# A graph-attention edge stream with its weighted sums one step earlier in the software pipeline

### Which function is being tuned?

```python
z = h @ W_func.T
concat_z = jnp.concatenate([z[edge_src], z[edge_dst], w], axis=-1)
e = leaky_relu(concat_z @ W_att.T)[:, 0]
m = segment_max(e, edge_dst)
e_exp = jnp.exp(e - m[edge_dst])
alpha = e_exp / segment_sum(e_exp, edge_dst)[edge_dst]
agg = segment_sum(alpha[:, None] * z[edge_src], edge_dst)
h_new = h + relu(h @ W_self.T + agg)          # nodes with edges
x = x + h_new
x = x + moe(layernorm(x))                     # router, top 2 of 8 experts
```

### What does the change do?

TensorE's `weighted` goes from lag 8, second in its list, to lag 7, behind the node stages and `runs_T`. VectorE's `add_sums` goes from lag 9 to lag 8 and keeps its place, ahead of `spread_rest`, whose lag stays 7. Every tile stage and the routing (`SETTLED + n`) get a lag smaller by one on all engines. The range of steps in which TensorE runs filler matmuls ends one index earlier. The work itself is unchanged.

```diff
-BUSY_FROM, BUSY_TO = GROUPS - SETTLED - 7, GROUPS - SETTLED + 2
+BUSY_FROM, BUSY_TO = GROUPS - SETTLED - 7, GROUPS - SETTLED + 1
...
-                                                 (SETTLED + 13, tiled(node_load))])
+                                                 (SETTLED + 12, tiled(node_load))])
...
-                run(pe, GROUPS, AHEAD, PEEL, [(4, score_rows_of), (8, weighted), (6, mirror_back),
-                                              (SETTLED + 11, tiled(share_behind)), (SETTLED + 13, tiled(node_parts)),
-                                              (SETTLED + 19, tiled(hn2_T)), (SETTLED + 21, tiled(logits_of)),
-                                              (5, runs_T), (SETTLED + 22, route), (0, later_scores)])
+                run(pe, GROUPS, AHEAD, PEEL, [(4, score_rows_of), (6, mirror_back),
+                                              (SETTLED + 10, tiled(share_behind)), (SETTLED + 12, tiled(node_parts)),
+                                              (SETTLED + 18, tiled(hn2_T)), (SETTLED + 20, tiled(logits_of)),
+                                              (5, runs_T), (7, weighted), (SETTLED + 21, route), (0, later_scores)])
...
-                run(dve, GROUPS, AHEAD, PEEL, [(5, runs), (7, largest), (0, plus_s1), (7, shifted_down), (9, add_sums),
-                                               (0, s2_at), (SETTLED + 9, tiled(settled_den)),
+                run(dve, GROUPS, AHEAD, PEEL, [(5, runs), (7, largest), (0, plus_s1), (7, shifted_down), (8, add_sums),
+                                               (0, s2_at), (SETTLED + 8, tiled(settled_den)),
```

More of the change, by code:

```diff
@@ L1112, in in_order @@
                 run(act, GROUPS, AHEAD, PEEL, [(7, exps), (7, spread), (6, back_copy), (6, distance), (0, later_scores),
[L1113 to L1117, removed]
+                                               (SETTLED + 11, tiled(aggT_copy)), (SETTLED + 9, tiled(share_of)),
+                                               (SETTLED + 9, tiled(idle_of)), (SETTLED + 15, tiled(std2)),
+                                               (SETTLED + 14, tiled(x2_store)), (SETTLED + 17, tiled(hn_second)),
+                                               (SETTLED + 19, tiled(hn2T_copy)), (SETTLED + 18, tiled(hn2_store)),
+                                               (SETTLED + 21, route)])
                 exp_of(len(ROUTES) - 1)
@@ L2056, in settled_den @@
                     den_of(j, k, r)
-                run(dve, GROUPS, AHEAD, PEEL, [(5, runs), (7, largest), (0, plus_s1), (7, shifted_down), (9, add_sums),
-                                               (0, s2_at), (SETTLED + 9, tiled(settled_den)),
[L2060 to L2065, removed]
+                run(dve, GROUPS, AHEAD, PEEL, [(5, runs), (7, largest), (0, plus_s1), (7, shifted_down), (8, add_sums),
+                                               (0, s2_at), (SETTLED + 8, tiled(settled_den)),
+                                               (SETTLED + 13, tiled(where_edge)), (0, s2_sum),
+                                               (SETTLED + 12, tiled(x_plus_hn)), (SETTLED + 13, tiled(residual)),
+                                               (0, plus_s2), (SETTLED + 14, tiled(stats2)), (SETTLED + 16, tiled(inv_std2)),
+                                               (0, leaky), (SETTLED + 14, tiled(mean_var2)),
+                                               (SETTLED + 16, tiled(neg_mean2)), (SETTLED + 21, tiled(logit_copy)),
+                                               (7, spread_rest), (0, later_scores), (SETTLED + 21, route)])
                 v.memset(tick[:, :], 0.0).then_inc(stream_over, 1)
```

### What does the profiler show before the change?

One profiled execution on the slowest core, in us unless ns is written; L12 is line 12 of the kernel. 1 busy time (PEld: TensorE's weight loads), 2 busy tenths in 40 slices (PEclk: granted clock), 3 DMA queues, 4 the chain that ended last, 5 costly groups with the idle time before them and its releaser, 6 DMA issues.

```text
span 1020.6 us, 19177 instructions
## 1 busy us (share of the span) xinstructions
PE 836.9 (82%) x4449; PEld 684.9 (67%) x4450; DVE 626.5 (61%) x2247; ACT 454.2 (45%) x1047; POOL 588.5 (58%) x554
## 2 busy tenths in 40 slices
PE   7665969757766766777578978999999999999995
PEld 3313445545655655656456756999999999999994
DVE  6444655557666677856667859646566565656553
ACT  5232433654565456546645852343434343443331
POOL 1477777777777777777777002645365453645332
PEclk9787979877888888788879978999999999999998
DMA  7986756564554545454555135444443522222221
GB/s 255 292 283 193 240 158 197 140 215 134 149 143 132 153 133 142 133 148 135 144 147 136 57 103 164 114 110 84 86 95 67 128 39 42 42 38 40 37 42 21
DMA packets 81429, 130.43 MB, mean 128 GB/s; under 512 B 21388, under 2 KB 56721, under 8 KB 80865
## 3 DMA queue, kind: packets, MB, share of 16 engines
q0 software_dynamic: 30720, 69.90, 28.9%
q1 hardware_dynamic: 43433, 53.17, 16.9%
q10 hardware_dynamic: 7200, 6.56, 1.9%
HBM read 111.71 MB, written 17.86 MB: 127 GB/s over the span
## 4 chain that ended last, share of the span: by engine, by line
PE 59%; DVE 13%; DMA 9%; POOL 7%; issue 7%; DVEq 2%; ACT 1%; POOLq 0%; ACTq 0%; SPq 0%
PE bank L1531 20%; PE bank L1467 12%; PE bank L1577 8%; POOL early L862 7%; DMA early<-ztab,early 7%; PE bank L1565 3%; PE bank L1428 3%; PE bank L1584 3%; DVE acc L2047 2%; PE bank L1334 2%; PE bank L1337 2%; PE bank L1298 1%; PE bank L1214 1%; DVE early L1991 1%; DVE W L2024 1%
## 5 line engine op out<-in xcount | busy, mean ns | idle before, releaser
L862 POOL DMA_INDIRECT early<-ztab,early x416 | 398.2, 957 | 159.0 <-issue 122.8
L1531 PE MATMUL bank<-split_w,operands 128*128 x1344 | 246.8, 327 | 1.3 <-DVE operands L2189 1.2
L1467 PE MATMUL bank<-early,W 128*128 128x258 f32 x832 | 232.2, 431 | 6.3 <-DVE W L2024 5.9
L1531 PEld LDWEIGHTS bank<-split_w,operands 128*128 128x128 f32 x1344 | 210.1, 189 | 5.3 <-issue 3.3
L1467 PEld LDWEIGHTS bank<-early,W 128*128 128x128 f32 x832 | 171.0, 215 | 54.8 <-issue 24.5
L928 POOL DMA_INDIRECT xg<-ttab,slot_rows x56 | 58.4, 1043 | 218.7 <-DVE late L2230 148.6
L1109 ACT ACTIVATE W<-early 128x128 f32<-128x128 f32 x208 | 91.0, 484 | 120.9 <-PE bank L1467 117.1
L1428 PE MATMUL bank<-ident,early 128*16 128x128 f32 x104 | 24.1, 379 | 127.1 <-DVE early L2007 127.0
L921 POOL DMA_INDIRECT out_rows<-late,slot_rows x56 | 90.7, 1619 | 41.4 <-DVE late L2230 16.5
L1189 ACT ACTIVATE late<-bank 128x384 f32<-128x384 f32 x56 | 27.3, 488 | 171.8 <-PE bank L1531 166.1
L1428 PEld LDWEIGHTS bank<-ident,early 128*16 128x16 f32 x104 | 10.4, 120 | 138.9 <-DVE early L2007 135.7
(11 more groups left out here) (257 smaller groups left out, 1378.4 us busy)
## 6 DMA issues: line engine op xcount, KB each, us to landing
W<-in_wt SPq DMA_DIRECT2D x26, 512.0 KB, 5.5
W<-in_experts SPq DMA_DIRECT2D x40, 266.5 KB, 2.8
early<-ztab,early POOLq DMA_INDIRECT x416, 2.8
W<-in_experts SPq DMA_DIRECT2D x3, 2132.0 KB, 9.4
early<-in_x SPq DMA_DIRECT2D x26, 128.0 KB, 2.1
early<-ztab SPq DMA_DIRECT2D x25, 128.0 KB
early<-in_xt SPq DMA_DIRECT2D x25, 128.0 KB
out_rows<-early ACTq DMA_DIRECT2D x25, 128.0 KB, 2.0
```

The source lines that it names most:

```text
L862: nc.gpsimd.indirect_dma_start(out=zg[:, k * KG + c, :], out_offset=None, in_=ztab, in_offset=bass.IndirectOffsetOnAxis(ap=src_here[:, k / ...
L1467: last = mm(ps[2 + k // 2 % 2][:, 0:ZR], prob_hot[:, k % 3, c * P:(c + 1) * P], zg[:, k * KG + c, :], start=(k % 2 == 0 and c == 0), stop= ...
L1531: last = mm(bank[:, 0:n], x[:, (k % 2 * KC + c) * P:(k % 2 * KC + c + 1) * P], split_w[:, bass.ds(at + (part + w + c * H), n)], start=(i = ...
```

### How long did it take before?

| what | value |
|---|---|
| median of three runs | 1024.45 us (1023.59 to 1024.88) |
| the profiled execution: its own time, its span | 1022.46 us, 1020.6 us |
| granted TensorE clock, mean | 0.908 of full speed |
| busy in 200 to 300 us (edge stream) | PE 69.37, DVE 61.65, ACT 52.41, POOL 75.65 us; clock 0.80 |
| busy in 600 to 1020 us (rest, mostly experts) | PE 398.32, DVE 246.63, ACT 154.97, POOL 187.44 us; clock 0.98 |
| one weighted-sum matmul (L1467), x832 | mean 431 ns |
| one accumulator addition (L2047), x104 | mean 481 ns |
| one VectorE spread operation (L2024), x208 | mean 360 ns |

### What was expected?

The prediction took GpSimd's issue of gathers to bound the edge stream. Its terms, +1.7 +0.4 -0.8 -0.4 and about +1.6 for lateness, gave +2.5 us, 1027.0 us, within 1021.5 to 1036 us.

### Did it help?

Slower: a run takes 2.0% more time than it did.

The kernel after the change takes 1045.58 us (median of 4 runs, 1041.18 to 1046.38), against 1024.02 us before (4 runs, 1023.55 to 1024.88). The ratio is 1.0202, with a 95% interval of 1.0179 to 1.0225: slower by 21.6 us. The profiled execution took 1045.56 us and has a span of 1043.7 us, at a mean granted TensorE clock of 0.909 of full speed (0.908 before).

The account below looks back on a forecast made before the run.

Parts of the forecast that it names:

- the turn-taking: TensorE and VectorE in the edge stream: addition waits for a sum startable only after VectorE's previous step, next spread behind it.
- the end of the stream: Last four sums: third waits for two additions and a spread, +1.7 us; transpose +0.4; routing work leaving, -0.8.
- Gathers as the bound of the stream before: Edge stream: GpSimd's issue of gathers sets the pace; freeing slots sooner returns at most 3.7 us, probably about none.
- the way to a faster end: TensorE's idle stretch ahead of score rows fills, clock stays up, stream end gains 3 us: 1021.5 us; faster 0.22.
- New waits of 2 to 3 us in four steps: VectorE in the edge stream: additions waiting for sums add 2 to 3 us of waits in every four steps.
- Waits for gathers swallow most of the new ones in the stream: VectorE's 2.7 us gather waits per four steps absorb most; routing steps may not, 1 to 3 us late, about +1.6.
- Skipped empty steps save nothing: Behind the last addition: the smaller lags skip empty steps and save nothing but one pair of fillers, 0.4 us.
- a pair of fillers: Behind the last addition: one pair of TensorE filler matmuls saved, -0.4 us.

### Why was the prediction wrong: right direction, one of two mechanisms, a size far too small?

The forecast was slower by 2.5 us, to 1027.0 us, within 1021.5 to 1036 us; the kernel took 1045.58 us, slower by 21.6 us (ratio 1.0202, 1.0179 to 1.0225).

**The main cause.** VectorE's addition now stands one step sooner and ahead of the spread of its step. It waits for a sum that TensorE can start only after VectorE's previous spread, and the next spread waits behind it, so the two engines take turns. In addition, once in four steps, the node matmuls and router logits, also one step sooner, stand on TensorE between the score-row transposes and that sum. VectorE waited 91.4 us for sums instead of 9.7. With only the additions' lag put back to 9 the kernel took 1022.79 us (ratio 0.9999): without the earlier additions nothing is lost. With the sums moved and the additions ahead of the spread but the stages unmoved, it took 1029.06 us (1.0054). With everything as changed but the node matmuls and logits put behind the sum, it took 1028.41 us (1.0058). So some 6 us are the turn-taking alone, and the other 15 or 16 us (1.0202 less 1.0054 to 1.0058) come from having the node matmuls and logits inside the turn.

**The step that failed.** The prediction named the turn-taking and came to 2.5 us in all. It put the stages' shift at nothing: it named the node matmuls only among the last sums of the kernel before and gave no price to their new place ahead of a sum that VectorE waits for. That omitted term is the larger part of the loss. The term for the end of the stream was also too small for the turn-taking by itself. The paragraphs below take the steps one by one.

**Gathers as the bound of the stream before: right.** I said that earlier slots can return 3.7 us at most. Moving the sums alone gave 1023.09 us, ratio 1.0008, nothing measurable, with GpSimd's waits for sums down to 0.3 us. TensorE's wait for scores, which I named as the way to a faster end, did shrink, from 116.0 to 50.9 us in that kernel, and gave nothing. After the whole change the gathers no longer set the pace: VectorE's waits for them fell from 60.0 to 10.2 us.

**New waits of 2 to 3 us in four steps: near the number, by luck.** 91.4 less 9.7 us over about 26 rounds of four steps is 3.1 us a round. But the turn-taking, the one mechanism that I had, gave 40.2 less 9.7 us with the stages unmoved, 1.2 us a round. The rest came from the node matmuls and logits: with them behind the sum the waits were 40.3 us.

**Waits for gathers swallow most of the new ones in the stream, 1.6 us late at the last gather: near for the turn-taking alone, wrong for the change.** With the stages unmoved VectorE was 1.3 us late at the last group, after 23 us of new waits for sums. But it was not the waits for gathers that shrank there (60.0 to 58.4 us); VectorE's other idle time did. With the whole change it was 9.6 us late there, 6.5 us at group 62 and 13.8 us at group 74, in the first routing. The new waits fell mostly on one step in four, the one behind the node matmuls: 47.5 us there, against 11.0 us with the node matmuls and logits behind the sum, where VectorE reached the last group 1.7 us sooner than in the kernel before.

**The end of the stream: too small, even for the turn-taking.** My sum for the end came to 1.3 us before the fillers. The way from the last group's first read to the last addition grew by 10.7 us (20.3 less 9.6). With the stages unmoved it grew by 7.5 us. I had let one sum of the last four wait for additions and a spread, 1.7 us; TensorE's wait there was 2.56 us, because three operations of the residual and logits (0.93 us) stand between the additions and the spread. And I had left the additions themselves unwaited. In fact each of the last four additions waited for its sum: 2.76, 1.67, 4.53 and 4.88 us; before the change only the last one did, 1.60 us. The 4.53 us wait spans the node matmuls and logits, 597.11 to 599.20 us, and a sum of 1.99 us. These matmuls cost TensorE the same in both kernels; what changed is that VectorE, and so the next spread, now waits for their end. Behind 2.56 us of idling the granted clock was 0.65 of full speed and a sum took 2.98 instead of 1.99 us.

**Skipped empty steps save nothing: held for the end, but the stages' shift was not neutral.** From the last addition to the first expert matmul the kernels take 42.8 us before and 43.4 us after (589.8 to 632.6, 610.1 to 653.5), so the 0.4 us that I had taken off for a pair of fillers can't be seen either. In the stream the shift of the stages alone cost 0.44% (1026.55 us), and VectorE's residual then waited 58.9 us for the node matmuls instead of 7.4. I had treated the shift as a relabelling, and it changes which stages share a step.

The Trainium skill, in "TensorE: Matmul & The Clock Gate" (section "Architectural detail: the array is 16× 32×32, not 1× 128×128"), says that ScalarE's and VectorE's queues are strictly first in, first out. The runs agree: the addition ahead of the spread gave 1029.06 us and behind it 1022.01 us, with the same lags. The skill's "Trainium Architecture — The Big Picture" (section "Inside one NeuronCore") says that the engines run in parallel and meet only through semaphores. The traces agree, in that VectorE's busy time stayed at 626.6 us (626.5 before) while its idle time grew.

What stays open: the 2.2 us that the expert part takes longer in the profiled execution; how the 15 or 16 us divide between node matmuls, logits and the transposes that moved with them; and why of the last four sums the first, behind 1.31 us of TensorE idling, kept a clock of 1.00 and the third, behind 2.56 us, did not.

### What carries over to other kernels?

In a software pipeline where every engine walks through a list in order, look at what a wait holds back. If the addition of step s needs a sum that starts after the last operation of step s-1, put it behind what feeds the next sum, or keep the old lag: with the stages as before, the same additions cost 6 us ahead of the spread and nothing behind it.

Before shifting stages that come once in four steps, write down which of them share a step on each engine and which of those stands ahead of something that is waited for. The stages' shift alone cost 3.9 us and the move of the sums alone nothing; sums and stages together cost nothing; sums and earlier additions cost some 6 us; and all three cost 21.6.

Idle time can hide a new wait, but only up to what there is of it, and only where it lies. Some 23 us of new waits in the stream made VectorE 1.3 us late at its end; 69 us (77.0 less 8.1), most of them in one step of four, made it 9.6 us late. Behind the last gather almost nothing was hidden: 7.5 and 10.7 us.

### What did the runs show that I had not expected?

Moving the sums out of TensorE's way cut its longest kind of wait by 65 us (116.0 to 50.9) without moving the end: 49 us of it reappeared as waits for the spread ahead of the sums (5.9 to 54.8 us).

The same shift of stages has different costs in different company: 0.44% with the sums in their old place (1026.55 us), and nothing with the sums last in TensorE's step (1022.79 us, ratio 0.9999). There the node matmuls stand ahead of the sum, and with the additions at lag 9 VectorE's residual waited only 16.6 us for them, against 58.9 us with a sum ahead of them.
